# Moving the output products of an attention kernel next to the scores, with the other engines' orders following

### Which function is being tuned?

```python
unary_weight = softmax(inputs @ unary_w.T + unary_b, axis=1).reshape(bs * n_head, -1, 1)
query = (inputs @ wq_w.T + wq_b).reshape(bs * n_head, -1, dph)
key   = (inputs @ wk_w.T + wk_b).reshape(bs * n_head, -1, dph)
value = (inputs @ wv_w.T + wv_b).reshape(bs * n_head, -1, dph)
mu_query = query - query.mean(axis=1, keepdims=True)
mu_key   = key - key.mean(axis=1, keepdims=True)
pair_weight = softmax(einsum('bnd,bmd->bnm', mu_query, mu_key) / sqrt(dph), axis=2)
output = ((unary_weight + pair_weight) @ value).reshape(bs, -1, attn_dim)
output = output + inputs @ res_w.T + res_b
```

### Which lines change?

In each slot TensorE runs the output products of group s-4 straight after the scores of group s-2, where before they stood behind the first half of the transposes. VectorE adds the residual to the output directly behind the maxima, and takes the key projection after both reciprocals. ScalarE takes both heads' exponentials one after the other and copies the first transposes behind them; the values copied are those of group s-2, at the end of the slot, where they were those of group s-3 ahead of the exponentials. The ring of value copies gets a third buffer for that.

```diff
--- before.py
+++ after.py
@@ -63,7 +63,7 @@
         def sem(name):
             return ctx.enter_context(nc.semaphore(name))
 
-        X_RING, SPLIT_RING, VR_RING, QK_RING, V_RING, ATTN_RING, OUT_RING = 6, SPAN + 3, SPAN + 6, 3, 2, 4, 2
+        X_RING, SPLIT_RING, VR_RING, QK_RING, V_RING, ATTN_RING, OUT_RING = 6, SPAN + 3, SPAN + 6, 3, 3, 4, 2
 
 
         ident = sb("ident", [128, 128])
@@ -268,19 +268,18 @@
                 last.then_inc(exp_done, 1)
 
             for s in range(FIRST, LAST):
-                a, c, t = s + SPAN + 1, s - 2, s - 3
+                a, c, t, v_next = s + SPAN + 1, s - 2, s - 3, s - 2
                 if exists(t - 1):
                     attn_t_copy(t - 1, 1)
                 if exists(a):
                     high_part(a)
-                if exists(t):
-                    token_values(t)
                 if exists(c):
                     exponentials(c, 0)
+                    exponentials(c, 1)
                 if exists(t):
                     attn_t_copy(t, 0)
-                if exists(c):
-                    exponentials(c, 1)
+                if exists(v_next):
+                    token_values(v_next)
                 if s % SPAN == 0 and exists(s):
                     act.wait_ge(u_max_ready, span(s))
                     for h in range(NH):
@@ -391,6 +390,8 @@
                     ).then_inc(u_soft_ready, 1)
                 if exists(c):
                     maxima(c)
+                if exists(d):
+                    output(d)
                 if exists(u):
                     values(u, 0)
                 if j == 0 and exists(s):
@@ -408,16 +409,14 @@
                     centre(s, QUERY)
                 if exists(c):
                     inverse(c, 0)
-                if exists(d):
-                    output(d)
                 if exists(u):
                     values(u, 1)
-                if exists(s):
-                    centre(s, KEY)
                 if exists(c):
                     inverse(c, 1)
                     if shared(c):
                         weights(c, 1)
+                if exists(s):
+                    centre(s, KEY)
                 if s == FIRST + 2:
                     constants()
                 if j == SPAN - 1 and exists(s + 1):
@@ -499,6 +498,8 @@
                 j = s % SPAN
                 if exists(c):
                     scores(c)
+                if exists(d):
+                    weighted(d)
                 if exists(u):
                     values(u, 0)
                 if j == 0 and exists(s):
@@ -521,8 +522,6 @@
                     project(s, QUERY)
                 if exists(t):
                     turn_attn(t, 0)
-                if exists(d):
-                    weighted(d)
                 if exists(u):
                     values(u, 1)
                 if exists(s):
```

### What does the profiler show before the change?

How to read it: one execution, slowest core, us unless ns; L and a number is a source line. 1 busy time by engine, 2 the same in 40 slices (tenths; PEclk the granted TensorE clock), 3 DMA queues, 4 the chain that set the end, 5 groups by cost and what they waited for, 6 DMA issues and landing times.

```text
span 452.4 us, 13507 instructions; the slowest of 8 cores (450.0 to 452.4 us)
## 1 busy us (share of the span) xinstructions
PE 422.2 (93%) x4800; PEld 358.7 (79%) x4800; DVE 365.5 (81%) x827; ACT 390.4 (86%) x1505; POOL 301.8 (67%) x574
## 2 busy tenths in 40 slices
PE   2588999999999999999999999999999999999974
PEld 2476788888888888888888888888888888767764
DVE  2798888988889888988888888988889888766652
ACT  2211999999999999999999999999999999899994
POOL 2722777677777777777777777777786777666641
PEclk9989999999999999999999999999999999999998
DMA  7132434434553454335653554345544433334331
GB/s 149 72 119 68 112 102 139 124 109 123 141 141 91 123 140 141 101 116 137 121 137 101 138 141 116 107 130 142 117 119 119 117 93 74 90 85 103 101 92 72
DMA packets 86659, 51.61 MB, mean 114 GB/s; under 512 B 69824, under 2 KB 70208, under 8 KB 86592
## 3 DMA queue, kind: packets, MB, share of 16 engines
q1 hardware_dynamic: 86592, 50.75, 42.7%
HBM read 17.17 MB, written 16.78 MB: 75 GB/s over the span
## 4 chain that ended last, share of the span: by engine, by line
PE 79%; ACT 12%; DVE 5%; DMA 2%; issue 1%; POOL 0%; SPq 0%; DVEq 0%
PE o_bank L491 13%; PE s_banks L466 13%; PE vru_banks L452 11%; PE t_bank L478 11%; ACT attn L265 6%; PE vru_banks L453 6%; PE qk_bank L441 6%; PE vru_banks L454 6%; PE qk_bank L442 6%; PE qk_bank L443 6%; ACT v L254 3%; ACT attn_t L259 2%; DMA x_in<-x 2%; DVE vr L337 2%; DVE xsum L329 1%
## 5 line engine op out<-in xcount | busy, mean ns | idle before, releaser
L228 POOL TENSOR_SCALAR attn<-attn,row_inv,unary 128x128 f32<-128x128 f32 x504 | 221.2, 456 | 116.9 <-DVE row_inv L356 115.6
L265 ACT ACTIVATE attn<-s_banks,neg_max 128x128 f32<-128x128 f32 x472 | 169.1, 384 | 8.5 <-DVE neg_max L350 6.9
L254 ACT COPY v<-vr 64x256 f32<-64x256 f32 x256 | 103.7, 405 | 2.3
L265 ACT ACTIVATION_READ_ACCUMULATOR attn<-s_banks,neg_max 128x1 f32 x472 | 104.5, 221 | 0.0
L217 POOL TENSOR_TENSOR x_lo<-x_in,x_hi 128x512 fp32r<-128x512 f32 x64 | 82.0, 1286 | 23.5 <-ACT x_hi L245 23.5
L452 PE MATMUL vru_banks<-wvru_hi,x_lo 128*128 128x258 f32 x240 | 81.0, 337 | 16.0 <-POOL x_lo L217 9.4
L337 DVE TENSOR_TENSOR vr<-vru_banks,bvru 128x512 f32<-128x512 f32 x120 | 82.2, 685 | 13.7 <-PE vru_banks L454 13.1
L259 ACT COPY attn_t<-t_bank 128x512 f32<-128x512 f32 x128 | 76.0, 594 | 18.2 <-PE t_bank L478 17.9
L321 DVE TENSOR_TENSOR qk<-qk_bank,offset 128x512 f32<-128x512 f32 x128 | 87.5, 684 | 2.3 <-PE qk_bank L443 2.1
L350 DVE TENSOR_REDUCE neg_max<-s_banks 128x4 f32<-128x512 f32 x118 | 75.8, 684 | 13.1 <-PE s_banks L466 13.1
L478 PE MATMUL t_bank<-ident,attn 128*128 128x128 f32 x512 | 77.8, 275 | 8.1 <-POOL attn L228 3.8
(11 more groups left out here) (54 smaller groups left out, 468.6 us busy)
## 6 DMA issues: line engine op xcount, KB each, us to landing
x_in<-x SPq DMA_DIRECT2D x64, 256.0 KB, 3.4
qk<-qk SPq DMA_DIRECT2D x128, 128.0 KB, 2.7
out<-o_sb SPq DMA_DIRECT2D x64, 256.0 KB, 3.4
wvru<-w_vru SPq DMA_DIRECT2D x1, 129.0 KB, 2.3
bvru<-b_vru SPq DMA_DIRECT2D x1, 129.0 KB, 7.7
wqk<-w_qk SPq DMA_DIRECT2D x1, 128.0 KB, 7.9
bqk<-b_qk SPq DMA_DIRECT2D x1, 2.0 KB, 6.5
```

Of the source, the lines that this page charges most:

```text
L228: last = nc.gpsimd.tensor_scalar(attn[:, c % ATTN_RING, g, b, :], attn[:, c % ATTN_RING, g, b, :], row_inv[:, c % 2, g, b:b + 1], unary[:, ...
L254: last = nc.scalar.copy(v[half(h), t % V_RING, g, :, :], vr[half(g), t % VR_RING, h, :, :])
L265: last = nc.scalar.activation(attn[:, c % ATTN_RING, g, b, :], score_banks(c)[:, g * BANK + b * N:g * BANK + (b + 1) * N], ACT.Exp, bias=n ...
```

### How fast was the old version?

| what | value |
|---|---|
| time, median of 3 runs | 456.38 us (454.56 to 500.96) |
| span of the profiled execution, slowest core | 452.4 us (cores: 450.0 to 452.4) |
| TensorE matmuls busy | 422.2 us, 93% |
| ScalarE busy | 390.4 us, 86% |
| VectorE busy | 365.5 us, 81% |
| GpSimd busy | 301.8 us, 67% |
| share of the chain that ended last | PE 79%, ACT 12%, DVE 5% |
| output products (L491), 128x64 | 2048 matmuls, 227 ns each |
| scores (L466), 64x128 | 944 records, 284 ns each |
| third value matmul (L454), 128x258 | 240 records, 286 ns each |
| row maxima (L350), one head of a group | 684 ns each |
| granted TensorE clock on this core | 0.992 of full speed |

### What was expected?

TensorE was taken to bound the kernel: 0.17 and about 0.10 us saved less about 0.10 for a new passage, counted as 0.15 us a slot, over 64 slots 9.6 us, giving 447 us, range 439 to 457.

### What happened to the run time?

Change in run time: +0.3%.

The changed kernel takes 457.29 us (median of 14 runs), the kernel before 455.84 us (14 runs). The ratio is 1.003 with a 95% interval of 1.0015 to 1.0044: a small loss, where a gain of 9.4 us was forecast. The profiled execution's own time was 457.99 us, its slowest core's span 456.2 us.

What follows compares the result with a forecast made beforehand.

Steps and rivals of the forecast that it cites:

- What bounds a full slot: Steady slot of 6.27 us: TensorE bounds it, with ScalarE close behind, idling only 0.25 us.
- What the slot gains: Each slot on TensorE: 0.27 - 0.10 = 0.17 us at most, of which 0.15 us was counted.
- the new passage: TensorE, from row halves to column halves: a new cost put at about 0.10 us, shown by no row.
- the way in: TensorE, into half tiles before the output products: 0.17 us of idle weight load a slot goes.
- the way out: TensorE, first value matmul after half tiles: 0.39 us against 0.286 us for its like, about 0.10 us saved.
- The gain was counted over 64 slots: Whole run: 0.15 us a slot over 64 slots makes 9.6 us on TensorE, which sets the end.
- the change of the drain: Slots at the end of the run: draining, like filling, was said to stay as it was.
- The ring: ScalarE's new order: second transposes, scores, maxima, exponentials, copy; 5.8 us, about 6.1 with hand-overs, under 6.27; may lose part of gain.
- The forecast's own way to a loss: Every slot: late copy of first transposes makes the ring set 6.4 us, about 465 us; slower by over 2% 0.09.
- My first theory: Follow-up forecast, drain: first transposes' copy put back between the heads' exponentials brings slots from 6.01 to about 5.4 us.
- A small term inside the full stretch: Second half of output products: the copy it waits for runs behind the value copies, some 0.3 us before it is needed.

### Why was the prediction wrong?

**Main cause.** The change makes each full slot about 0.14 us shorter and gives that back when the value projections have ended, in the drain, where ScalarE's new order lengthens the usual slot from 5.40 to 6.01 us. Over the cores' medians the 52 full slots gained 7.20 us (333.95 to 326.75), the nine intervals of the drain lost 6.63 (48.84 to 55.47), the stretch behind the last scores 1.35 and the filling 0.52. The proof is one run: with ScalarE's order of before in the drain slots alone, and everything else as changed, the drain took 48.97 us and the kernel 449.26 us, 0.9871 of the kernel before (0.9853 to 0.989), where the change as made stands at 1.003.

**What bounds a full slot: right.** TensorE was named as the bound. It shows no wait for another engine in a steady slot of either kernel, and the 0.25 us that ScalarE idled in a slot before was enough for the gain.

**What the slot gains: right in sum, by luck in its terms.** The forecast was 0.17 us for a passage of TensorE from full tiles into half tiles, plus 0.10 for a passage out of them, minus 0.10 for the new passage from row halves (scores) to column halves (output products), of which 0.15 was counted. In the steady slots shown, transposes followed by output products took 0.53 us from start to start before (204.38 to 204.91); followed by value matmuls they took 0.41 after (204.86 to 205.27), so the way in was worth 0.12. The value block behind the output products took 0.83 us before (205.99 to the line below), behind transposes 0.80 after (205.27 to 206.07), so the way out was worth 0.03. From the timeline of the kernel before:

```profile
206.82 0.40 PE L441 MATMUL qk_bank<-x_hi,wqk_lo 128*128 128x512 f32 x1
```

The new passage costs nothing that shows: 1.09 us after the scores began the next block begins, whether it is full tiles (before) or output products (after). Together that is 0.15 us. Two gains were put too high, by 0.12 us in all, and a cost of 0.10 us did not appear; the errors cancelled.

The Trainium skill, "TensorEngine Tiling (Array Packing)", Key Properties, says that changing the tiling mode drains TensorE. That agrees with the 0.12 us more in front of the half tiles; between row halves and column halves, also two modes, no run here shows more than leaving the row halves for full tiles does.

**The gain was counted over 64 slots, with filling and draining unchanged: wrong, and this is the step that failed.** Only 52 intervals are full ones, which makes 7.2 us and not 9.6. Behind them no value projections and no input splits are left, so TensorE is not the bound; in the kernel before ScalarE's own work is, at 5.40 us. The prediction put the change of the drain at nothing, without a row for it. It cost 6.63 us, and the filling 0.52.

**The ring: its size was right, and it was held against the wrong slot.** The prediction saw that ScalarE's new order closes a ring of second transposes, scores, maxima, eight exponentials and a copy, put it at 5.8 us and about 6.1 with hand-overs, and set this against the full slot of 6.27 us. The trace of the changed kernel shows that ring in the drain, at 6.02 us. Against 5.40 it loses 0.6 us a slot. The kernel before with ScalarE's new order alone bears it out: 462.9 us, 1.0157 of before, drain 55.16 us. TensorE's and VectorE's items put back in the drain, with ScalarE's new order kept, changed nothing: 456.59 us, ratio 1.0026, drain 55.39 us. The forecast's own way to a loss, this ring setting every slot at 6.4 us, did not come about: the usual full slot was 6.13.

**Which item of ScalarE's order.** Both, and not one by one. With the copy of the first transposes alone put back in the drain the usual slot took 6.23 us (456.83 us in all), through a ring that holds the value copies at the slot's end; with the value copies alone put back it took 6.35 us (457.87 us), through the two copies standing back to back. My first theory named the former copy alone, and it fell.

**ScalarE's new order is not a mistake in the full slots.** TensorE's and VectorE's changes with ScalarE's old order throughout gave a steady slot of 6.46 us and 461.7 us in all, 1.0125 of before, because the first transposes now come later and hold up the second head's exponentials. That ring I had not foreseen either. ScalarE's new order alone took 1.07 us off the 52 full slots (332.88 us), so of the 7.20 us some 6.1 need the other two engines' orders as well.

**A small term inside the full stretch.** The prediction said that ScalarE's copy of the second transposes would be done some 0.3 us before the second half of the output products needs it. It is so in the usual slot. Once in eight slots ScalarE has the exponentials of the unary weights to take as well, and in the new order they stand between the value copies and that copy. There the copy comes late and TensorE's weight load waits 0.24 us. From the timelines of ScalarE and of the weight loads, kernel after:

```profile
189.47 0.56 ACT L259 COPY attn_t<-t_bank 128x512 f32<-128x512 f32 x1
```

```profile
190.08 0.55 PEld L490 LDWEIGHTS o_bank<-v,attn_t 128*64 128x64 f32 x16 [0.24 <-ACT attn_t L259]
```

The output products took 1.40 us from their start to that of the next block there (189.30 to 190.70), against 1.08 in the usual slot. The slot in which this falls is the only one of the eight that grew, from 6.69 to 6.83 us. With ScalarE's new order alone it stayed at 6.69 us; there the output products come later in the slot.

**What stays open.** The stretch behind the last scores grew by 1.35 us. It goes with TensorE's granted clock: in this stretch the eight cores show 0.80 to 1.00 of full speed and 14.44 to 16.68 us before, and 0.60 to 0.93 and 15.13 to 17.53 us after. At like clock the lengths are alike (0.89: 15.48 and 15.59 us before, 15.13 after; 0.80: 16.68 before, 16.48 after). With ScalarE's old order in the drain the stretch took 14.59 us. Why the clock fell further after the change was not tested. The last interval of the drain was 6.47 us on four cores and 6.01 to 6.27 on the others, at full clock; this is open too.

### What carries over to other kernels?

A software pipeline has several regimes. Work out the bound of the filling and of the draining slots as well, and hold every ring of hand-overs that a new order makes against the shortest slot that it will meet, not against the steady one: the last stretch of the run, with 10 scores blocks of 64, gave back here all that 52 full slots had gained. When the trace shows the steady slot shorter and the time is not, cut the run into stages by one recurring block before looking for contention. And where an order helps one regime and harms another, it can be switched at the border: with ScalarE's old order in the drain alone the kernel kept the gain (449.26 us, ratio 0.9871).

### What did the runs show of the hardware?

Going from half tiles of rows (64x128) straight to half tiles of columns (128x64) cost no more than going from the former to full tiles: 1.09 us from start to start of the blocks either way, and no idle weight load between them, whereas going from full tiles to either kind shows 0.17 us of it in the steady slots (once 0.19).

The granted clock of TensorE fell in the last stretch of both kernels. From 420 us to the end of the span it was 0.79 of full speed on the changed kernel's slowest core and 0.94 on that of the kernel before. In windows of 0.5 us from 434 us on it reads 1.00 or 0.50, other than in those in which it changes, so these means are mixtures of the two levels, 2.4 and 1.2 GHz. In the same stretch TensorE was busy for 25.3 of 36.2 us after and 22.9 of 32.4 us before. After, it was busy for 2.00 us of 432 to 434, 1.03 of 434 to 436 and 0.35 of 436 to 438, and the clock fell at about 437.7 us; before, it was busy for 1.04 us of 440 to 442 and 0.21 of 442 to 444, and the clock fell at about 445 us. It rose again in both while TensorE was busy, at about 441 and 448.5 us. That idle time of TensorE brings the fall is suggested by this and was not tested.
